# A second PSUM bank for the up products of an expert FFN, one working bank fewer, and a new order of work on every engine

### What does this kernel compute?

```python
x = x + 0.5 * ffn(layernorm(x))          # 8 experts, top 2 by softmax(x @ gate_w), plus a shared expert
x = x + attention(layernorm(x))
x = x + 0.5 * ffn(layernorm(x))

# ffn, per expert e (128 -> 256 -> 128), and once more for the shared weights
hid = silu(x @ w_gate[e]) * (x @ w_up[e])
y = y + w_per_expert[:, e:e + 1] * (hid @ w_down[e])

# attention: 16 query heads of size 8, 4 key heads; each head is split in two halves of 4
a1 = causal_attn(q1, k1, v, scale, mask)
a2 = causal_attn(q2, k2, v, scale, mask)
y = concat([a1 - lambda * a2, a1 + lambda * a2]) @ Wo.T
```

### Which lines change?

- The up product alternates between two PSUM banks (by c modulo 2), so step c waits for `hid` of step c - 2 where it waited for that of step c - 1.
- The working banks are five instead of six.
- For the first FFN the up product waits for the weights' low parts by expert itself, where it was covered by the gate product's wait for all but the first.
- `PATIENCE` is 0 instead of 0.02, and all weights in `AHEAD` and `PREFER` are others. So the order of steps on every engine, and the bank of every working step, may differ everywhere.

What is computed, the instructions and their shapes are as before.

```diff
-WORK_BANKS = 6
+WORK_BANKS = 5
-PATIENCE = 0.02
-
-AHEAD = (56.27, -25.38, 20.05, -10.6, 270.03, -506.12)
+PATIENCE = 0
+
+AHEAD = (702.77, -161.67, 20.26, -9.48, 252.8, -1178.53)
...
-    "down_proj": (-231.99, -176.07, 96.41, 29.59, -1510.02, 46.9), "exp": (0, -4.45, -126.15, 87.36, -25.91, -199),
...
+    "add_att": (-0.7, 145.45, -223.27, -37.3, -47.65, 11.86), "all_odds": (-57.78, -24.33, 0, 25.6, 35.41, 161.01),
...
@@ def ffn(f, l), in plan()
-            step(T, "up_proj", c, after=[("gate_proj", c), ("split_lo", n + 1) if n else ("split_first_lo", 1), back("hidden", 1)])
+            step(T, "up_proj", c, after=[("gate_proj", c), ("split_lo", n + 1) if n else ("split_first_lo", 1), back("hidden", 2)])
...
-        g_ps, u_ps = bank[0], bank[1]
-        work_ps = bank[2:2 + WORK_BANKS]
+        g_ps, u_ps = bank[0], bank[1:3]
+        work_ps = bank[3:3 + WORK_BANKS]
...
@@ hidden(c), on VectorE
-                v.tensor_tensor(hid[:, c % 3, :], act_g[:, c % 2, :], u_ps[:], ALU.mult).then_inc(hid_done, 1)
+                v.tensor_tensor(hid[:, c % 3, :], act_g[:, c % 2, :], u_ps[c % 2][:], ALU.mult).then_inc(hid_done, 1)
...
@@ up_proj(c), on TensorE
-                if c:
-                    pe.wait_ge(hid_done, c)
-                else:
-                    pe.wait_ge(w_lo_done, 2)
+                if c >= 2:
+                    pe.wait_ge(hid_done, c - 1)
+                if f == 0:
+                    pe.wait_ge(w_lo_done, n + 2)
...
-                    ins = product(u_ps[:, h * SEQ:(h + 1) * SEQ], w_hi[:, e, 1, k], w_lo[:, e, 1, k], x_hi[:, b, :], x_lo[:, b, :])
+                    ins = product(u_ps[c % 2][:, h * SEQ:(h + 1) * SEQ], w_hi[:, e, 1, k], w_lo[:, e, 1, k], x_hi[:, b, :], x_lo[:, b, :])
```

More of the change, by code:

```diff
@@ new lines @@
+    "add_att": (-0.7, 145.45, -223.27, -37.3, -47.65, 11.86), "all_odds": (-57.78, -24.33, 0, 25.6, 35.41, 161.01),
+    "balance": (-51.81, 12.06, -59.61, 111.34, 6.84, -19.8), "below_one": (-13.5, -1.5, -388.11, 7.19, -500.12,
+    71.51), "best_two": (606.91, -55.87, 42.01, 211, -62.9, 42.49), "choose": (17.06, 48.68, -42.05, 80.03, 58.46,
+    -57.28), "clear_v": (17.44, 220.49, 368.04, -14.81, 198.43, 199.74), "collect": (-93.84, 8.83, 3.51, 33.22,
+    79.99, -163.54), "combine": (-18.53, -18.18, -35.03, 123.61, -1.94, 60.31), "compare": (-21.34, 12.02, -32.89,
@@ new lines @@
+    49.41, -105.49, 0), "count": (0, -64.56, -70.89, -110.34, -68.49, 43.93), "denominators": (11.35, 38.85, 190.99,
+    232.3, -12.29, -102.82), "down_proj": (-24.24, -167.65, 7.66, 0, -1560.46, 68.48), "exp": (2.61, -2.42, 310.42,
+    -36.54, 18.27, 6.33), "fill_q": (216.84, -94.55, -46.08, -479.24, -18.89, 88.29), "gate_max": (48.2, -9.46, 0,
+    152.93, -53.14, 33.55), "gate_proj": (23.54, 8.05, 59.22, 0.57, 131.12, 171.74), "gate_tanh": (40.5, 50.29,
+    123.29, 49.84, 1.72, -148.16), "gated_v": (1.14, -1.31, 29.99, 260.16, 80.82, 3.07), "guess": (-30.18, -230.38,
@@ new lines @@
+    -564.35, 11.71, 0, -7.37), "hidden": (261.19, 294.84, 17.53, 10.69, -63.45, -60.5), "inverse": (-1.47, 31.26,
+    110.18, 104.07, -91.99, 146.46), "invert_two": (-126.34, -18.48, -30.76, 0, -19.25, 36.96), "keep_o": (40.53,
+    -110.62, -47.53, -4.69, 186.18, 21.28), "keep_qkv": (118.68, 8.75, 143.45, -28.48, 23.56, -40.58), "less_max":
+    (-93.62, 174.36, -253.97, -124.07, 28, 62.36), "load_table": (83.06, -117.31, 71.25, -65.6, -97.81, -186.77),
+    "logits": (0, -0.69, 55.14, 42.87, 37.74, 672.63), "lower": (-10.82, 3.02, -19.37, 81.95, -44.55, 0),
@@ new lines @@
+    "make_blocks": (424.64, 135.72, -187.75, -14.81, -58.7, -22), "make_gain": (-2.34, -77.25, -6.47, -80.57, -86.6,
+    78.05), "make_ident": (47.84, 0, 14.82, -38.7, -10.78, 46.73), "make_lambda": (-61.23, 0, -25.11, -447.07,
+    -16.69, 109.84), "make_ranks": (74.67, -30.52, -178.74, -37.07, -211.56, 95.85), "make_rotary": (55.63, 100.13,
+    406.77, 35.85, 0, 74.03), "mean_sq": (137.45, -0.48, -9.13, 3.38, 28.22, 0.29), "mix": (0.42, 3.64, -37.48,
+    0.38, -20.64, -1.99), "moments": (-164.06, -0.48, -32.53, 15.82, -4.77, 7.59), "newton": (108.71, -101.31,
@@ new lines @@
+    -35.78, 50.11, -9.73, 56.24), "normalise": (-54.25, -67.94, 5.46, -214.24, 104.44, -22.18), "normed": (-12.88,
+    -0.48, -76.86, -308.84, -93.93, 0), "odds": (122.94, 3.99, -14.85, 50.4, -13.08, 103.69), "out_proj": (-10.87,
+    -7.44, 0.49, -149.72, -66.93, 23.55), "place_k": (106.09, -8.95, 41.37, -29.62, 0, 188.1), "place_q": (77.45,
+    102.94, 115.05, 46.06, 0.06, 35.99), "place_q2": (140.78, -147.52, -88.21, 30.55, 32.53, 44.57), "place_v":
+    (280.48, 37.78, 5.06, 43.46, 28.75, 28.42), "power": (84.12, 3.92, -46.99, -14.17, -92.9, -114.09), "project":
@@ new lines @@
+    (-89, 242.99, -43.77, 27.02, -68.11, 107.84), "raise_two": (-40.83, -0.48, 0, 3.38, 57.85, 2.68), "rotate":
+    (151.44, 0, 6.52, -47.25, 67.05, 54.56), "row_max": (23.43, -58.19, 27.67, 47.65, 241.53, 14.06), "scale_heads":
+    (-22.84, 54.96, -100.67, 57.08, 0, 84.44), "score_max": (-20.8, 20.28, -660.15, 102.84, -15.86, -17.03),
+    "scores": (-49.35, -4.81, -38.27, -0.77, -65.54, 30.18), "shift": (-35.52, -42.15, -30.22, 68.78, 22.13,
+    -13.79), "shift_hi": (0, -215.85, -6.99, -3.99, 11.75, 31.94), "silu": (-135.98, 45.97, 0, -22.97, 12.32,
@@ new lines @@
+    -20.34), "silu_mul": (69.62, 350.27, 176.74, -33.18, 77, 4.7), "split_att_hi": (119.39, -8.43, 133.8, 102.28,
+    73.32, -265.28), "split_att_lo": (25.75, 33.7, 116.14, -220.59, 49.16, -20.02), "split_first_hi": (128.59,
+    -96.94, 82.03, -94.59, 195.2, 254.34), "split_first_lo": (-193.1, -103.41, 313.37, 54.75, 21.88, 0.29),
+    "split_gate_hi": (67.15, -158.22, 123.85, 50.26, 23.42, 0), "split_gate_lo": (119.42, 154.74, 295.77, 12.61,
+    171.67, 188.21), "split_hi": (71.69, -40.15, 117.5, 64.93, -0.31, 3.36), "split_lo": (122.21, 31.28, -42.08,
@@ new lines @@
+    -59.29, 10.59, -113.57), "stack": (-8.03, 0, -11.59, -90.01, 78.86, 0), "stack_hi": (-1.01, -83.71, -15.18,
+    -891.98, 121.01, 0), "stats": (-14.3, -14.96, 40.33, 21.49, -149.28, 0), "sum_two": (396.64, 0, -4.77, 135.23,
+    30.91, 131.43), "times_lambda": (50.03, -0.48, -130.01, 134.11, -0.87, 159.21), "turn_k": (54.98, 48.85, 10.24,
+    -1.96, -117.71, 69.85), "turn_o": (-23.5, -86.98, 101.72, 3.32, 0, -28), "turn_q": (-5.47, -25.79, -356.59,
+    0.09, 79.72, 0.69), "turn_q2": (310.24, -4.24, 27.17, 97.94, -22.85, -5.35), "turn_v": (-58.52, -58.77, -169.7,
@@ new lines @@
+    -20.44, -30.73, -85.14), "turn_x": (47.01, 54.26, 123.19, 60.27, -12.82, 260.43), "turn_ya": (224.21, -0.56,
+    -37.14, 11.86, -24.31, -86.04), "unmask_k": (357, 12.28, -16.2, -439.47, 116.69, -80.93), "up_proj": (-112.19,
+    523.26, 66.56, 24.64, -48.75, 71.75), "values": (-3.5, -93.1, 2.36, 87.12, -8.42, 65.56), "warm_up": (85.29,
+    -103.4, -55.55, 47.37, 0, 226.41), "weights": (-125.37, -0.96, 202.38, 174.01, -9.3, -377.2), "x_hi": (221.23,
+    -78.85, 197.8, -156.59, 15.06, -29.44), "x_lo": (28.66, -14.33, -101.19, 29.87, 15.13, 3.61), "ya_hi": (34.99,
@@ L116 @@
+    -109.49, 28.92, -6.05, -109.99, 28.12), "ya_lo": (41.4, 54.53, -54.13, 33.98, 32.85, -221.27),
 }
```

### What did one profiled run look like?

How to read it: one execution, slowest core, us unless ns; L and a number is a source line. 1 busy time by engine, 2 the same in 40 slices (tenths; PEclk the granted TensorE clock), 3 DMA queues, 4 the chain that set the end, 5 groups by cost and what they waited for, 6 DMA issues and landing times.

```text
span 157.7 us, 3475 instructions; the slowest of 8 cores (156.8 to 157.7 us)
## 1 busy us (share of the span) xinstructions
PE 149.7 (95%) x1175; PEld 130.0 (82%) x1175; DVE 124.8 (79%) x425; ACT 84.9 (54%) x166; POOL 21.6 (14%) x79
## 2 busy tenths in 40 slices
PE   5979999999999998789999999999999999999992
PEld 4768999899999974566686686697979999999992
DVE  1459798978579999999898998779659897955563
ACT  4244698133513295697997999784732144321310
POOL 3603550002160006520000000200000010000000
PEclk9999999999999999999999999999999999999999
DMA  5899200000000000000000000000000000010001
GB/s 74 236 314 297 98 4 2 0 4 0 0 0 6 2 0 0 0 4 0 0 6 0 0 0 4 0 0 6 0 0 6 0 0 0 4 33 0 0 0 33
DMA packets 2848, 4.48 MB, mean 28 GB/s; under 512 B 400, under 2 KB 1680, under 8 KB 2832
## 3 DMA queue, kind: packets, MB, share of 16 engines
q1 hardware_dynamic: 2832, 4.27, 9.5%
HBM read 4.01 MB, written 0.26 MB: 27 GB/s over the span
## 4 chain that ended last, share of the span: by engine, by line
PE 76%; DVE 18%; issue 4%; POOL 0%; DVEq 0%; POOLq 0%
PE bank L1219 16%; PE bank L1164 11%; PE bank L1166 9%; PE bank L1165 9%; PE bank L1277 5%; PE bank L1306 5%; DVE mx L1066 4%; PE bank L1160 4%; DVE x_sb L976 3%; PE bank L1289 3%; DVE hid L961 3%; PE bank L1252 3%; PE bank L1294 2%; PE bank L1320 2%; PE bank L1310 2%
## 5 line engine op out<-in xcount | busy, mean ns | idle before, releaser
L1164 PE MATMUL bank<-x_hi,w_hi 128*128 128x256 f32 x144 | 44.6, 309 | 0.5 <-DVE hid L961 0.3
L1165 PE MATMUL bank<-x_hi,w_lo 128*128 128x256 f32 x144 | 40.2, 279 | 0.0
L1166 PE MATMUL bank<-x_lo,w_hi 128*128 128x256 f32 x144 | 40.2, 279 | 0.0
L1219 PE MATMUL bank<-w_raw,hid 128*128 128x128 f32 x288 | 37.9, 276 | 1.0 <-DVE hid L961 1.0
L1219 PEld LDWEIGHTS bank<-w_raw,hid 128*128 128x128 f32 x288 | 34.8, 191 | 1.3 <-DVE hid L961 1.2
L707 ACT ACTIVATE act_g<-bank 128x512 f32<-128x512 f32 x27 | 16.2, 599 | 34.6 <-PE bank L1166 26.9
L1066 DVE TENSOR_REDUCE mx<-bank 128x4 f32<-128x512 f32 x48 | 31.4, 680 | 1.8 <-PE bank L1277 1.7
L1164 PEld LDWEIGHTS bank<-x_hi,w_hi 128*128 128x128 f32 x144 | 27.2, 189 | 3.1 <-DVE hid L961 1.2
L961 DVE TENSOR_TENSOR hid<-act_g,bank 128x512 f32<-128x512 f32 x36 | 24.6, 682 | 6.0 <-PE bank L1166 5.7
L1165 PEld LDWEIGHTS bank<-x_hi,w_lo 128*128 128x128 f32 x144 | 27.3, 190 | 0.0
L1166 PEld LDWEIGHTS bank<-x_lo,w_hi 128*128 128x128 f32 x144 | 27.1, 188 | 0.0
(11 more groups left out here) (144 smaller groups left out, 221.1 us busy)
## 6 DMA issues: line engine op xcount, KB each, us to landing
w_raw<-in_experts_dram SPq DMA_DIRECT2D x8, 384.0 KB, 9.1
x_sb<-in_x_dram SPq DMA_DIRECT2D x2, 128.0 KB, 3.9
w_raw<-in_experts_dram SPq DMA_DIRECT2D x1, 256.0 KB, 4.0
wa_raw<-in_att_w_dram SPq DMA_DIRECT2D x1, 176.0 KB, 10.7
w_raw<-in_experts_dram SPq DMA_DIRECT2D x1, 128.0 KB, 3.7
out_dram<-x_sb SPq DMA_DIRECT2D x1, 128.0 KB, 1.8
out_dram<-x_sb SPq DMA_DIRECT2D x2, 64.0 KB, 1.6
small<-in_small_dram SPq DMA_DIRECT2D x1, 28.0 KB, 3.4
```

Source lines behind the costliest of these rows:

```text
L1164: t_.matmul(o, a_hi, m_hi, start=start, stop=False)
L1165: t_.matmul(o, a_lo, m_hi, start=False, stop=False)
L1166: return t_.matmul(o, a_hi, m_lo, start=False, stop=stop)
L1219: ins = t_.matmul(ps_of("down_proj", c)[:, j * DIM:(j + 1) * DIM], hid[:, c % 3, tokens], w_raw[:, e, 2, h * P:(h + 1) * P], start=h == 0, ...
```

### How long did it take before?

| | before |
|---|---|
| median of 3 runs | 159.33 us (159.12 to 159.46) |
| the profiled execution | 159.77 us, span 157.7 us |
| spans of the 8 cores | 156.8 to 157.7 us |
| TensorE (PE) busy | 149.7 us (95%) |
| VectorE (DVE) busy | 124.8 us (79%) |
| ScalarE (ACT) busy | 84.9 us (54%) |
| GpSimd (POOL) busy | 21.6 us (14%) |
| granted TensorE clock | 0.997 to 1.0 of full speed on every core |
| chain that ended last, by engine | PE 76%, DVE 18%, issue 4% |

### What was predicted before the run?

The prediction took TensorE to bound the kernel nearly everywhere. It summed -0.8 (`hid` waits) + 0.4 (lost working bank) - 0.3 (new order) = -0.7 us, so 158.6 us, with a range of 157.0 to 160.6 us.

### Did it help?

The edit hardly moved the run time (+0.44%).

The changed kernel takes 160.11 us (159.9 to 160.28) against 159.46 us (159.12 to 159.56) for the kernel before on the same chip: a ratio of 1.0044, with a 95% interval of 1.0029 to 1.0060. It is slower by 0.65 us.

A forecast was written before the change was run, and what follows sets the result against it.

The forecast's parts named there:

- 0.8 us gained where up products wait for `hid`: In the FFNs, the second up bank removes waits for the `hid` before: at most 1.2 us, counted as about 0.8 us.
- 0.3 us gained by the new order: In the slack of the first 20 us and 60 to 70 us, 4.4 us idle, the new order gains 0.3 us.
- the bank term: In attention, five working banks lengthen TensorE's 0.8 us of waits for score maxima by about half, 0.4 us lost.
- both stretches: Attention from 80 to 90 us and late FFN from 140 to 150 us: TensorE's matmuls busy for all 10 us.
- The way to the other side: Five banks starve TensorE through all of attention, waits of 0.8 us become three times as long, 160.5 us; chance of slower 0.33.

### Why was the prediction wrong?

The forecast was 158.6 us, 0.7 us faster; the kernel became 0.65 us slower, 160.11 us. The sum had three terms: 0.8 us gained where up products wait for `hid`, 0.4 us lost to one working bank fewer, 0.3 us gained by the new order.

**The main cause: attention needs the sixth working bank.** Attention, from its first key transpose to the first gate product of FFN 2, grew from 50.78 to 52.83 us, by 2.05 us. Two more kernels isolate it. They take the steps in exactly the order of one of the two kernels and differ in the banks alone. The old order with five working banks takes 54.41 us there. The new order takes 51.66 us when, in attention, the second up bank serves as a sixth working bank (below: "the sixth bank lent back"):

```
attention, us, mean of 8 cores    six working banks   five working banks
old order                              50.78                54.41
new order                              51.66                52.83
```

The 51.66 and the 54.41 us were taken on another chip than the other two, at full clock in this stage; the old order with six working banks took 50.75 to 50.78 us in attention on all three chips.

The lost bank costs the old order 3.63 us. The replanned order wins 1.58 us of it back (54.41 less 52.83), and 2.05 us remain. Of these, 1.17 us come back as soon as a sixth bank is there, with no step moved. The other 0.88 us lie in an order that suits five banks better than the old one and six banks worse. Whether some other order for five banks would lose less was not tried on the chip.

How a bank acts here: each unit of scores keeps its bank until VectorE has taken the maxima, and each unit of shifted scores until ScalarE has taken the exponentials. With fewer banks TensorE has less done ahead, and VectorE runs out of scores: its waits for them are 1.7 us before, 2.8 us after, and 4.0 us with the old order on five banks. With the sixth bank lent back to the new order they are 2.1 us. These waits rank the four kernels as attention does, but they account for only some half of what it lost (1.1 of 2.05 us, 2.3 of 3.63 us, 0.4 of 0.88 us). That the bank costs the time is shown by the kernels; which waits make up the rest is not shown.

PSUM has 8 banks in this kernel, and all 8 were taken before the change, so the second up bank could only come out of the working banks. The Trainium skill, "PSUM — Partial Sum Buffer", section "Specifications (TRN2)", has the same number, 8 banks per partition, each of 512 FP32 values. The trace agrees as far as it can: a unit of scores is written as 128x512 f32, so by that size it fills a bank.

**The step that failed is the size of the bank term, and the row it was taken from.** The forecast priced the lost bank by TensorE's own waits for score maxima, 0.8 us before, and let them grow by half, 0.4 us. Those rows did not move: 0.7 us after, while attention lost 2.05 us; and with the old order the lost bank alone cost 3.63 us, nine times the term. TensorE's busy time hides such waits, since the ends of its matmuls are modelled: from 80 to 105 us it reads 25.00 us busy before and 24.86 us after, but with 201 matmuls before and 195 after. What grew is the time from one start to the next. The 48 score matmuls of 512 columns hold TensorE for 15.2 us before and for 17.2 us after, where the shortest such interval, 0.23 us, would make 11.0 us of all 48 (an estimate from these rows). So attention was not full before, though its matmuls read as busy. This sum places the time and does not name its cause: with the sixth bank lent back to the new order it is still 17.1 us, while other intervals are shorter.

The page before had a sign of it. From 80 to 90 us the weight loads were busy for 6.88 of 10 us, and from 140 to 150 us for 10.00, while the matmuls read 10.00 in both; the forecast took both stretches for full. The Trainium skill, "Perfetto Trace Analysis", section "Identifying the Most-Contended Engine", warns of this reading: the busy share of matmuls is no good measure of how close TensorE is to its peak, since they are pipelined, and the share of its peak arithmetic and the busy share of the weight loads are to be used instead. The trace agrees so far as the two stretches do differ, 6.88 against 10.00 us. But the share of the loads depends on the shapes as well: the 64 products of probabilities and values (line 1306) load 128x32 in 0.11 us each, for matmuls of 0.60 us. So 6.88 us is no measure of the slack.

**The gain in the FFNs was too small in the sum, and its cause half right.** The forecast counted 0.8 us for up products that no longer wait for `hid`, and 0.3 us for the new order. FFN 0 and 1 became shorter by 1.51 us, and FFN 2 and 3 up to the last `hid` by another 0.27 us. The waits of TensorE for `hid` before gate and up products did vanish. But on a chip whose clock fell in FFN 0 and 1, the old order with a second up bank there gained nothing: 158.01 us in the mean of the cores, against 157.79 us for the kernel before. With the new order in FFN 0 and 1 it was 157.19 us. So there the gain came with the new order, whose up products can stand where the old order could not have them; that this placing is what does it is a reading that no run isolates. How much the bank alone gives at full clock was not run.

**The order was counted as a gain of 0.3 us, as if separate.** It is not separate: at the lowered clock all of the measured gain in FFN 0 and 1 came with it, it repairs 1.58 us of the bank's loss in attention, and it costs 0.22 us in the tail, which the forecast did not count at all. There the last `hid` waits 0.81 us for a down product that frees its buffer, and four weighted additions stand behind it, 2.83 us of VectorE without a gap.

The sum as measured is -1.51 + 2.05 - 0.27 + 0.22 = +0.49 us, against 0.50 us in the two spans (157.35 and 157.85 us, mean of the cores).

**The way to the other side was named, but its number came near by luck.** The forecast said, as the lesser case, that five banks might starve TensorE through attention, that its waits of 0.8 us would become three times as long, and that the time would then be 160.5 us; it came to 160.11 us. The place was right. The waits did not become three times as long, they stayed at 0.7 us. And the number does not follow from them: three times 0.8 us are 1.6 us more, which on 159.33 us gives 160.9 us without any gain and 159.8 us with the 1.1 us of gains in the sum.

The gain in the FFNs is real. With the new order in FFN 0 and 1, and the old one with six working banks from attention on, attention takes 50.74 to 50.75 us, and the lead is carried through it: the mean of the cores over the runs is 0.60 and 0.48 us shorter than that of the kernel before, on two chips, with standard errors of the difference of 0.11 and 0.05 us. The time of the slowest core, by which the kernels are judged, does not show it: the ratios to before are 0.9977 (0.9935 to 1.0018) and 0.9991 (0.9968 to 1.0015). The clock fell in FFN 0 and 1 on both chips; whether the kernel gains more where it does not fall was not run.

### What carries over to other kernels?

A bank moved from a shared pool to one stage must be priced in the stages that live on the pool. TensorE's own waits for a free bank did not show the price here, 0.8 and 0.7 us; the consumers' waits for a filled bank moved with it, 1.7 to 2.8 us, and still showed only about half. The price itself came from a build with the old order and one bank fewer. Where TensorE reads 100% busy, compare how many matmuls it does in a window, and how long the same matmuls take from one start to the next. A buffer that is needed in one stage only can be lent out in the others. And an order of work is only good for the buffers that it was made for: in attention one order was better than the other by 1.6 us with five banks and worse by 0.9 us with six.

### What did the runs show of the hardware?

On two of the three chips the granted clock of TensorE fell from 1.0 to 0.81 on both dies, at 18.1 to 21.0 us in the profiled executions. TensorE was busy for all of the 2 us before the fall, on every core. The clock rose again to 1.0 at 22.5 to 25.6 us on one die and at 33.4 to 35.3 us on the other, with TensorE busy for all of the microsecond before the rise. In one execution the four cores of one die did not have it equally long: two for 6.8 us and two for 3.8 us. On the third chip, that of the main comparison, the clock stayed at 1.0 until the tail, with the kernel before and the changed one, and with TensorE busy for 4.00 of 4 us from 16 to 20 us. 0.81 is neither 2.4 GHz nor its half, 1.2 GHz. The Trainium skill, "TensorE: Matmul & The Clock Gate", in the note on the peak-current limiter, states such a third level for a whole die, 13/16 or 81.2%; the trace agrees with 0.81 on all four cores of a die. That page also says that it is held while the load lasts; here it was released while FFN 0 and 1 were still running, and the measurement decides.

What it costs depends on the slack of the order. On the die that had it from 19 us to between 22.8 and 25.6 us, the kernel before began attention at 53.46 us, and at 53.45 us on the chip whose clock stayed at 1.0. The kernel with the new order in FFN 0 and 1 and the old one from attention on began it at 52.63 us, where the changed kernel had 51.93 us at full clock: nothing against 0.70 us. On the die that had it for 15 us, the same two comparisons give 54.35 against 53.49 us and 53.69 against 52.00 us: 0.86 against 1.69 us.
